# Pair products written over the shifted rows, one transfer per chunk, and another placement of a first layer and its split

**Profile.** The page is one execution under the profiler, slowest core; times in us unless marked ns, Lnnn a source line. Parts: engine busy times, 40 slices in busy tenths (PEclk is TensorE's granted clock), DMA queues, the critical chain, the costliest instruction groups (busy, mean ns, idle before and its releaser), DMA issues.

```text
span 683.2 us, 9554 instructions
## 1 busy us (share of the span) xinstructions
PE 632.8 (93%) x2505; PEld 460.2 (67%) x2505; DVE 563.6 (82%) x1177; ACT 517.2 (76%) x1687; POOL 310.6 (45%) x277
## 2 busy tenths in 40 slices
PE   0459999999999999999999999999999999999998
PEld 0127777777777777777777777777777777775583
DVE  0536888989898989888888989898989888899790
ACT  3036888878787888887888878787888887897693
POOL 5878446373636363646446373636361313001500
PEclk9999999999999999999999999999999999999999
DMA  7425413131212222222313131222222200401000
GB/s 255 122 59 146 98 35 91 32 82 35 65 55 60 57 69 51 66 61 51 75 35 91 32 74 43 59 59 65 53 69 49 62 11 5 152 2 32 0 1 0
DMA packets 68075, 42.01 MB, mean 61 GB/s; under 512 B 49563, under 2 KB 52635, under 8 KB 67638
## 3 DMA queue, kind: packets, MB, share of 16 engines
q1 hardware_dynamic: 61666, 38.43, 20.8%
q0 software_dynamic: 5120, 1.29, 2.0%
q10 hardware_dynamic: 1236, 1.70, 0.8%
HBM read 38.16 MB, written 1.94 MB: 59 GB/s over the span
## 4 chain that ended last, share of the span: by engine, by line
PE 75%; DVE 15%; issue 2%; POOL 2%; ACT 1%; DMA 0%; DVEq 0%
PE l L553 18%; PE l L554 16%; PE l L555 16%; PE l L511 13%; DVE cur L451 7%; DVE acc L479 5%; PE gm L520 5%; DVE cur_lo L437 2%; POOL looked L310 1%; PE gm L589 1%; PE l L567 1%; PE gm L587 1%; PE gm L586 1%; DVE cur_lo L492 1%; PE et L501 1%
## 5 line engine op out<-in xcount | busy, mean ns | idle before, releaser
L384 ACT ACTIVATE prod<-l,e_tile 128x128 f32<-128x128 f32 x1536 | 458.0, 507 | 113.1 <-PE l L555 94.0
L553 PE MATMUL l<-w_lo,cur_hi 128*128 128x512 f32 (+1 forms) x640 | 304.9, 476 | 12.2 <-DVE cur_lo L437 10.6
L479 DVE SCALAR_TENSOR_TENSOR acc<-l,e_tile,acc 128x128 f32<-128x128 f32 x704 | 203.6, 342 | 63.4 <-PE l L555 58.7
L212 POOL TENSOR_TENSOR rows<-rows 117x512 f32<-117x512 f32 (+1 forms) x105 | 136.2, 1297 | 244.2 <-PE l L511 243.9
L554 PE MATMUL l<-w_hi,cur_lo 128*128 128x512 f32 (+1 forms) x640 | 247.2, 386 | 0.0
L555 PE MATMUL l<-w_hi,cur_hi 128*128 128x512 f32 (+1 forms) x640 | 246.8, 386 | 0.0
L451 DVE TENSOR_REDUCE cur<-prod 128x64 f32<-128x1664 f32 x128 | 239.9, 1875 | 0.1
L310 POOL DMA_INDIRECT looked<-table,idx x160 | 159.1, 994 | 36.2 <-issue 28.8
L553 PEld LDWEIGHTS l<-w_lo,cur_hi 128*128 128x128 f32 x640 | 120.4, 188 | 67.1 <-issue 17.0
L554 PEld LDWEIGHTS l<-w_hi,cur_lo 128*128 128x128 f32 x640 | 120.7, 189 | 45.5 <-issue 25.5
L555 PEld LDWEIGHTS l<-w_hi,cur_hi 128*128 128x128 f32 x640 | 120.3, 188 | 24.4
(11 more groups left out here) (43 smaller groups left out, 179.9 us busy)
## 6 DMA issues: line engine op xcount, KB each, us to landing
rows<-scratch SPq DMA_DIRECT2D x368, 78.0 KB
looked<-table,idx POOLq DMA_INDIRECT x160, 2.6
rows<-f SPq DMA_DIRECT2D x1, 2496.0 KB, 9.5
e_block<-e_tile SPq DMA_DIRECT2D x128, 9.8 KB
gram<-f SPq DMA_DIRECT2D x1, 1280.0 KB, 8.3
gram<-f SPq DMA_DIRECT2D x1, 1216.0 KB, 11.1
scratch<-looked SPq DMA_DIRECT2D x16, 72.0 KB, 2.3
wt<-w_top ACTq DMA_DIRECT2D x1, 768.0 KB, 4.5
```

Source lines behind the costliest of these rows:

```text
L212: product(rows[0:k, 2 + NC1 + m % 2, :], rows[0:k, group % 2, :], rows[0:k, 2 + c, :], ALU.mult).then_inc(made, 1)
L384: last = nc.scalar.activation(prod[:, par, :, r * FB + j], l2[k % RING][:, j * M:(j + 1) * M], ACT.Copy, scale=e_tile[:, i % 2, q, f:f + 1])
L479: nc.vector.scalar_tensor_tensor(total, part, scale, acc[:, a, :], ALU.mult, ALU.add).then_inc(dve_products, 1)
L553: nc.tensor.matmul(out, hi, w1_lo[:, cols], start=True, stop=False)
```

**Starting point.**

| what | value |
|---|---|
| median of 3 executions | 688.48 us (687.02 to 688.5) |
| profiled execution: time, span | 685.15 us, 683.2 us |
| busy over the span: PE, PEld | 632.8 us (93%), 460.2 us (67%) |
| busy over the span: DVE, ACT, POOL | 563.6 us (82%), 517.2 us (76%), 310.6 us (45%) |
| busy in the 37 us from 113 to 150: PE, DVE, ACT, POOL | 36.29, 33.09, 30.29, 19.18 us |
| busy in the 37 us from 39 to 76: PE, DVE, ACT, POOL | 30.21, 21.24, 21.67, 29.01 us |
| granted TensorE clock, whole span | 0.995 of full speed |
| mean of one gather (L310, POOL) | 994 ns, x160 |
| TensorE's idle time ended by POOL's products (L511) | 4.1 us, once |
| TensorE's idle time ended by row transfers (L501) | 28.7 us in two waits, the longer 26.0 us |
| TensorE's idle time ended by the split (L553, after DVE L437) | 10.6 us in 15 waits |

**Reference program.**

```python
e = jnp.stack([tbl_0[ids[:, 0]], ..., tbl_38[ids[:, 38]]], axis=1)   # (512, 39, 16)
x0 = xk = e
for W in [f0, f1, f2]:                     # f0: (39*39, 128); f1, f2: (128*39, 128)
    z = jnp.einsum('bfd,bgd->bfgd', x0, xk).reshape(b, f * g, d)
    cur = jnp.einsum('bpd,pm->bmd', z, W)
    outs.append(cur)
    xk = cur
z = jnp.sum(jnp.concatenate(outs, axis=1), axis=-1)                  # (512, 384)
h = jnp.concatenate([z, dense_ctx], axis=1)
h = jnp.maximum(h @ W_top1 + b_top1, 0.0)
h = jnp.maximum(h @ W_top2 + b_top2, 0.0)
y = h @ W_top3
```

**Patch.** The products of a chunk are written over the shifted rows of that chunk instead of into two buffers of their own, so a product waits only for its rows, and the next group's shifted rows wait for the chunk's matmul. The three copies of the plain rows come by one transfer, and so do the up to three shifts of a chunk. Chunks, transposition and the split into `cur_hi` and `cur_lo` stand at other banks; the first group has places of its own. The two zero fills of `e_block` go from GpSimd to VectorE's start, ahead of the sum of the first layer's weights. The indices are made for group 0 first; of the ten gathers of group 2, five stand ahead of the first product and five behind, and up to two gathers follow every product.

```diff
--- before.py
+++ after.py
@@ -38,6 +38,7 @@
 LQ = -(-F // LK)
 LREM = F - (LQ - 1) * LK
 LOOKED = 3
+EARLY = 5
 
 ACT_BANKS = (1, 2, 4, 5, 7, 8)
 DVE_BANKS = tuple(b for b in range(NB) if b not in ACT_BANKS)
@@ -51,8 +52,11 @@
 NDENSE = 16
 
 
-LAYER1_AT = {(0, 6): 0, (1, 1): 1, (1, 6): 2, (2, 0): 3, (2, 4): 4, (2, 8): 5, (3, 2): 6}
-E_TURN_AT = (0, 4)
+
+LAYER1_AT = {(0, 4): 0, (0, 9): 1, (1, 3): 2, (1, 7): 3, (2, 1): 4, (2, 4): 5, (2, 8): 6}
+E_TURN_AT = (0, 2)
+FIRST_LAYER1_AT = {(1, 2): 0, (1, 5): 1, (1, 8): 2, (2, 1): 3, (2, 4): 4, (2, 7): 5, (3, 0): 6}
+FIRST_E_TURN_AT = (1, 0)
 GRAM_LAG = 2
 GRAM_AFTER = 0
 GRAM_COPY = 1
@@ -203,13 +208,11 @@
                 eng.wait_ge(pairs_made, (group - 1) * NC1 + c + 1)
 
         def make_pairs(eng, product, group, c, made):
-            m = group * NC1 + c
             if c == 0:
-                eng.wait_ge(a_in[group % 2], 16 * JC * (group // 2 + 1))
-            eng.wait_ge(b_in[c], 16 * chunk_shifts(c) * (group + 1))
-            wait(eng, layer1_chunks, m - 1)
+                eng.wait_ge(a_in[group % 2], 16 * (group // 2 + 1))
+            eng.wait_ge(b_in[c], 16 * (group + 1))
             k = chunk_shifts(c) * F
-            product(rows[0:k, 2 + NC1 + m % 2, :], rows[0:k, group % 2, :], rows[0:k, 2 + c, :],
+            product(rows[0:k, 2 + c, :], rows[0:k, group % 2, :], rows[0:k, 2 + c, :],
                     ALU.mult).then_inc(made, 1)
 
         @block.sync
@@ -220,6 +223,7 @@
                 sp.dma_start(w1_raw[:, cols], f1[:, cols]).then_inc(w1_in[h], 16)
 
             def write_rows(group):
+
                 r = group % LOOKED
                 sp.wait_ge(gathered[r], 16 * LQ * (group // LOOKED + 1))
                 at = scratch.offset + group * EXT * ROW
@@ -237,24 +241,23 @@
                 if group >= 2:
                     wait_pairs(sp, group - 2, NC1 - 1)
                     sp.wait_ge(e_turned, group - 1)
-                for j in range(JC):
-                    sp.dma_start(rows[j * F:(j + 1) * F, group % 2, :],
-                                 scratch[group, 0:F, :]).then_inc(a_in[group % 2], 16)
+                at = scratch.offset + group * EXT * ROW
+                sp.dma_start(rows[0:KC, group % 2, :],
+                             bass.AP(scratch.tensor, at, [[0, JC], [ROW, F], [1, ROW]])).then_inc(a_in[group % 2], 16)
 
             def load_shifted(group, c):
-                if group >= 1:
-                    wait_pairs(sp, group - 1, c)
-                for j in range(chunk_shifts(c)):
-                    k = c * JC + j
-                    sp.dma_start(rows[j * F:(j + 1) * F, 2 + c, :],
-                                 scratch[group, k:k + F, :]).then_inc(b_in[c], 16)
+                wait(sp, layer1_chunks, (group - 1) * NC1 + c + 1)
+                at = scratch.offset + (group * EXT + c * JC) * ROW
+                n = chunk_shifts(c)
+                sp.dma_start(rows[0:n * F, 2 + c, :],
+                             bass.AP(scratch.tensor, at, [[ROW, n], [ROW, F], [1, ROW]])).then_inc(b_in[c], 16)
 
             def load_block(group):
                 sp.wait_ge(e_tile_made, group + 1)
                 if group >= 2:
                     sp.wait_ge(gram_done, (group - 1) * GT)
                 else:
-                    sp.wait_ge(block_zero, group + 1)
+                    sp.wait_ge(block_zero, 2)
                 for b in range(TB):
                     at = slice(b * D, (b + 1) * D)
                     sp.dma_start(e_block[at, group % 2, :, b, 0:F],
@@ -266,20 +269,18 @@
                 load_shifted(0, c)
             write_rows(1)
             load_fields(1)
-            load_shifted(1, 0)
-            load_shifted(1, 1)
+            for c in range(NC1):
+                load_shifted(1, c)
             load_block(0)
-            for c in range(2, NC1):
-                load_shifted(1, c)
             write_rows(2)
             for i in range(NG - 1):
                 if i + 2 < NG:
                     load_fields(i + 2)
-                    for c in range(4):
+                    for c in range(2):
                         load_shifted(i + 2, c)
                 load_block(i + 1)
                 if i + 2 < NG:
-                    for c in range(4, NC1):
+                    for c in range(2, NC1):
                         load_shifted(i + 2, c)
                 if i + 3 < NG:
                     write_rows(i + 3)
@@ -297,10 +298,12 @@
         @block.gpsimd
         def _(pool):
             pool.wait_ge(ids_in, 32)
-            nc.gpsimd.tensor_tensor(idx[:, :, :], raw_ids[:, :, :],
-                                    base[:, :].unsqueeze(1).to_broadcast([P, NG, LQ]),
-                                    ALU.add).then_inc(idx_made, 1)
-            pool.wait_ge(idx_made, 1)
+
+            def make_indices(groups):
+                n = groups.stop - groups.start
+                nc.gpsimd.tensor_tensor(idx[:, groups, :], raw_ids[:, groups, :],
+                                        base[:, :].unsqueeze(1).to_broadcast([P, n, LQ]),
+                                        ALU.add).then_inc(idx_made, 1)
 
             def gather(group, q):
                 r = group % LOOKED
@@ -312,20 +315,25 @@
                     in_offset=bass.IndirectOffsetOnAxis(ap=idx[0:n, group, q:q + 1], axis=0),
                 ).then_inc(gathered[r], 16)
 
-            for group in range(LOOKED):
-                for q in range(LQ):
-                    gather(group, q)
-                if group == 0:
-                    for r in range(2):
-                        nc.gpsimd.memset(e_block[:, r, :, :, :], 0.0).then_inc(block_zero, 1)
-
+            make_indices(slice(0, 1))
+            pool.wait_ge(idx_made, 1)
+            for q in range(LQ):
+                gather(0, q)
+            make_indices(slice(1, NG))
+            pool.wait_ge(idx_made, 2)
+            for q in range(LQ):
+                gather(1, q)
+            for q in range(EARLY):
+                gather(2, q)
+            ahead = [(2, q) for q in range(EARLY, LQ)]
             for i in range(NG - 1):
-                ahead = list(range(LQ)) if i + LOOKED < NG else []
+                if i + LOOKED < NG:
+                    ahead += [(i + LOOKED, q) for q in range(LQ)]
                 for c in range(NC1):
                     make_pairs(pool, nc.gpsimd.tensor_tensor, i + 1, c, pairs_made)
-                    for q in ahead[:2 - c % 2]:
-                        gather(i + LOOKED, q)
-                    ahead = ahead[2 - c % 2:]
+                    for x in ahead[:2]:
+                        gather(*x)
+                    ahead = ahead[2:]
 
             for c, cols in enumerate(W2_CHUNKS):
                 pool.wait_ge(w2_hi_made, c + 1)
@@ -386,9 +394,9 @@
                     last.then_inc(act_products, 1)
                     if b == GRAM_COPY and n >= GRAM_LAG:
                         copy_gram(n - GRAM_LAG)
-                    if r == 3 and q == 0 and i + 1 < NG:
+                    if r == 3 and q == (0 if i > 0 else 1) and i + 1 < NG:
                         copy_e(i + 1)
-                    if r == 3 and q == 3 and i + 1 < NG:
+                    if r == 1 and q == 3 and i + 1 < NG:
                         copy_hi(i + 1)
 
             act.wait_ge(w2_in, 16)
@@ -416,13 +424,15 @@
 
         @block.vector
         def _(dve):
-            dve.wait_ge(w0_in, 32)
-            nc.vector.tensor_tensor(ws[0:KC, :], ws[0:KC, :], ws_b, ALU.add).then_inc(ws_made, 1)
+            for r in range(2):
+                nc.vector.memset(e_block[:, r, :, :, :], 0.0).then_inc(block_zero, 1)
             dve.wait_ge(consts_in, 16)
             for r in range(2):
                 dve.wait_ge(block_zero, r + 1)
                 for t in range(GT):
                     nc.vector.tensor_copy(e_block[:, r, t, :, F], same_sample).then_inc(block_ones, 1)
+            dve.wait_ge(w0_in, 32)
+            nc.vector.tensor_tensor(ws[0:KC, :], ws[0:KC, :], ws_b, ALU.add).then_inc(ws_made, 1)
             for h, cols in enumerate(W1_PARTS):
                 dve.wait_ge(w1_hi_made, h + 1)
                 nc.vector.tensor_tensor(w1_lo[:, cols], w1_raw[:, cols], w1_hi[:, cols].bitcast(F32),
@@ -481,7 +491,7 @@
                         done += 1
                     if r < HALVES and n > 0:
                         reduce_products(n - 1, r)
-                    if r == 2 and q == 3 and i + 1 < NG:
+                    if r == 1 and q == 3 and i + 1 < NG:
                         split_lo(i + 1)
                         sum_cur1(i + 1)
             for h in range(HALVES):
@@ -495,7 +505,7 @@
         @block.tensor
         def _(pe):
             def turn_e(group):
-                pe.wait_ge(a_in[group % 2], 16 * JC * (group // 2 + 1))
+                pe.wait_ge(a_in[group % 2], 16 * (group // 2 + 1))
                 wait(pe, e_tile_made, group)
                 for t in range(GT):
```

(9 more changed lines are left out.)

**After the run.** The edit cost 3.7% of the run time.

The change made the kernel slower: 712.78 us median (710.68 to 713.67) against 687.75 us (684.96 to 688.5), four executions each, a ratio of 1.0369 with a 95% interval of 1.0347 to 1.0391. The profiled execution after took 713.67 us, with a span of 711.8 us.

The account below looks back on a forecast made before the run. TensorE was taken to set the pace in the steady part. From 688.5 us, 8.5 for hand-overs and 7 for the first group came off, 1.5 for the start was added: 674.5, taken as 674 us, range 665 to 682.

Parts of the forecast that it names:

- Fewer transfers matter little: Row transfers in the queue: joining them was put at little effect, as TensorE doesn't wait for the queue; no term.
- The first group's excess of 7.4 us: Group 0, 44.0 us against 36.57 for a steady group: five gathers put behind and later chunk places save 7 us.
- The start loses 1.5 us: Start: VectorE's weight splits fall on the first group's gathers, 2 us lost, less 0.5 for a first layer without product buffers.
- Doing without product buffers: First layer in the start: having no product buffers was to give back 0.5 us of the 2 us charged.
- A hand-over between groups loses 0.88 us: Between groups TensorE waits for VectorE's split; moving it earlier frees 0.3 to 0.88 us, likeliest 0.6, over 14: 8.5 us.
- strongest way to the other side: Early split stalls bank 6 by what it saves, group 0's products late, start costs 4 us: 692 us; slower chance 0.04.
- The most that it said could go, about 22 us: Whole kernel: with TensorE's own work unchanged, no more than about 22 us could be saved.

**Why the prediction was wrong.**

The forecast was 674 us, faster by 14; measured were 712.78 us against 687.75, slower by 25. The main cause is the joined row transfer, which takes the rows of three shifts of 39 fields at once. In the changed kernel's form, with the shift as the outermost dimension (3 entries), rows came at 72 GB/s with 0.26 of the DMA engines' time in use, where the separate transfers of 39 rows had 178 GB/s and 0.61. Each chunk of the first group came some 3.2 us after the one before, and TensorE's second layer started at 60.63 instead of 38.83 us. With the transfers alone put back, everything else as changed, the kernel took 681.87 us, 30.9 us less than the changed kernel and 0.9926 of the kernel before (0.9899 to 0.9952). With one transfer per chunk kept, and the source's dimensions in the other order (39 entries outermost), it took 681.42 us in one execution. So it is neither the number of transfers nor their size: it is over how many DMA engines one transfer is spread. In the traces three packets of row transfers were under way at once with 3 entries outermost (3.0 on average in the start), and about ten in both other forms (10.0 and 9.5).

- *"Fewer transfers matter little, since the queue isn't what TensorE waits for."* This step failed. It put the joined transfers at nothing, taking a transfer's form as neutral and looking at the queue alone, though the first group's rows are waited for by everything; measured, they cost the 30.9 us: in the profiled executions 17.9 us in the start (60.63 against 42.73) and 12.8 us in group 0 (47.80 against 35.02). The page of the profile also counts their width: 368 transfers of 39 rows gave 49563 packets under 512 B, the joined ones 45147. The difference is 4416. That is exactly what comes out if each of the 368 transfers posts 13 small packets (4784) and the joined ones post 3, or 2 for the last chunk with its two shifts (112 x 3 + 16 x 2 = 368). The Trainium skill, page "DMA: Bandwidth & Descriptors", section "Why a DMA increments its semaphore by 16 and not by 1", says that such a transfer uses the largest number of engines up to 16 that divides the slowest dimension longer than one on both sides, and that each engine used posts one increment of the semaphore. By that rule 39 rows run on 13 engines and 3 x 39 rows on 3. The packet counts agree to the last packet. With the field outermost the count was 46443, that is 45147 - 368 + 128 x 13.

- *The first group's excess of 7.4 us would go, 7 us saved, since GpSimd's first product would come earlier.* The gain was there, and hidden: with the transfers put back, group 0 took 35.02 us instead of 44.02, 9.0 us less and more than the excess. But the step named one of two waits. Before, TensorE stood 4.06 us for GpSimd's first product and 2.73 us for the plain rows of group 1; with the transfers put back it stood for neither. Which of the later places, the order of the gathers and the products in place took these waits away, no run tells apart. In the kernel as changed group 0 took 47.80 us. The eight block transfers stood in the queue behind seven slow row transfers, and the first third-layer matmul waited 8.16 us for them; with the transfers put back that wait is gone. The other 4.6 us of the 12.8 us between these two are slow steps of TensorE, 0.43 us from matmul to matmul instead of 0.23: 2.3 us over the first four banks and 2.3 us behind the wait. Behind the wait the granted clock was 0.56 of full speed. In the first banks the profile gives 1.00, so what slowed these stays open.

- *The start loses 1.5 us, as the weight splits fall on the first gathers.* The mechanism was right, the size too small: with the transfers put back the second layer still started 3.9 us later than before (42.73 against 38.83), and the last gather of group 0 ended 3.7 us later (22.28 against 18.57). In the changed kernel two gathers took 3.36 and 2.52 us instead of 0.94, and the last one ended 4.4 us later. With VectorE's weight splits held back until these gathers had landed, it ended at 18.03 us instead of 23.00 and the second layer started 4.8 us earlier; the kernel took 709.53 us in one execution, 3.3 us under the median of the changed kernel. Doing without product buffers gave next to nothing back: with the transfers put back, the first layer's matmuls of group 0 took 9.28 us, before the change 9.45.

- *A hand-over between groups loses 0.88 us to the split of the first layer's result, and 0.6 us of it would come back, 8.5 us in all* (14 x 0.6 is 8.4). This step failed by itself, and would have missed without the transfers as well: the period of a group went from 36.58 to 36.65 us, in the changed kernel and with its transfers put back. The wait for the split did shrink (1.05 to 0.66 us from start to start), and the wait for the second bank grew by 0.54 us (1.09 to 1.63). The prediction had named this backlog of VectorE, in its strongest way to the other side, and weighed it too low. With VectorE's sum of the first layer cut to one sample of 32, which takes 0.52 us of its work from each group, the second bank came 1.11 us after the first, and the period fell to 36.25 us. So it is VectorE's backlog that sets the hand-over once the split stands early.

- At one hand-over the forecast gain did come, with nothing cut from VectorE's work: from group 0 to group 1 the second bank came 1.07 us after the first, and group 1 took 36.2 us, some 0.4 less than before, in the changed kernel and with its transfers put back. In group 0 the last first-layer chunk stands two banks later, behind (3, 0) instead of (2, 8), and VectorE comes to the hand-over with less of a backlog: its first product of bank 6 starts 0.16 us before the next group's first matmul (108.27 against 108.43), and 0.46 us behind it at a later hand-over (511.55 against 511.09). The other chunks of group 0 stand elsewhere too, and no run moved the last chunk alone, so a gain at every hand-over from such a place is likely but not shown.

So of the prediction's terms that for group 0 held, and only once the transfers were out of its way. The most that it said could go, about 22 us, is not the sum of its terms either: 14 x 0.88 and 7.4 make 19.7. Without the joined transfers the change is worth 4.7 us by the medians (681.87 against 686.55) and 2.2 us by the profiled executions (spans of 681.0 and 683.2). These 2.2 us are 9.0 won in group 0, 3.9 lost in the start, 0.4 lost in groups 1 to 14, and 2.5 lost behind the last group's start. That last difference is told in part. Some 1.0 us of it is the second layer of the last group, which has the longer wait for the second bank. Some 1.4 us is a longer wait for the split fields of the third layer (2.1 us against 0.7). That wait was 2.1 us too with the transfers put back and with the weight splits held back, 0.7 us with the sum cut short, and not among the waits at all with the field outermost; no run isolated it, and its cause stays open.

**What to carry to other kernels.**

Before joining transfers, look at the outermost dimension of both sides: a short one can cost far more than the saved issue time. Here, with 3 entries outermost, the way from the end of the first group's gathers to the second layer took 37.6 us, against 20.5 with separate transfers; with 39 outermost it took 21.3. The mean DMA share of a stretch together with its GB/s, and the count of the smallest packets, show how wide a transfer runs. An instruction that waits for a busy engine is not sped up by standing earlier in that engine's order; the wait goes to what it was moved ahead of, unless work leaves the engine or, as at the first hand-over here, the engine comes to that place with less of a backlog.

**What the runs showed of the hardware.**

- The width of a transfer could be read from the page of the profile: the numbers of packets under 512 B differ by exactly what 13 for each transfer of 39 rows (or with 39 entries outermost) and 3, or 2 for two shifts, for each joined one would give, in all three forms. The number of row packets under way at once agrees: 10.0 and 9.5 on average against 3.0.
- A slow transfer also holds the queue that issues it: seven chunk transfers took 15.93 us to leave the SP queue with 3 outermost and 5.77 us with 39, though their number was the same and the bytes almost so.
- VectorE's subtraction of two 128x2560 tiles in SBUF stretches gathers that GpSimd issues meanwhile, from 0.94 to 3.36 us, and the stretching went along when the subtraction was moved (3.18 and 2.30 us, on gathers of group 1). The Trainium skill, page "SBUF — State Buffer", section "Who interferes with whom", says that a VectorE instruction with two inputs in SBUF contends with a GpSimd instruction that reads SBUF; the kernel holds the gathers' indices there, so the traces agree.
- After the 8.16 us in which TensorE waited for the block transfers, the clock granted from 88.5 to 93.4 us was 0.56 of full speed on average, near the lower of the two levels (1.2 of 2.4 GHz), and from 93.4 us on 1.00. The wait so cost more than its own length, some 2.3 us more.
